# Three buffers for the experts' squared rows, and the last three tasks' outputs row tile by row tile with a bank for each

## The edit

The squared rows (HHI, HLO) and what they are made from (HID, HLOW) get a third buffer each. The "in" of task n+2 now goes ahead of the "out" of task n, and batch 0 ends one place earlier in TASKS. The lists behind "experts n" are thus another sequence, while the written orders that draw on them stay as they are. For the last three tasks, "in" of both remaining tasks goes ahead of the "out" of the task before them, and their outputs are made row tile by row tile. For the last expert of batch 1 each row tile has a bank of its own, and VectorE adds, and takes the statistics of, tiles 0 and 1 together, then 2, then 3, behind all that is left of batch 0; the roots and the scaling come last.

```diff
--- before.py
+++ after.py
@@ -49,8 +49,9 @@
 E_ = 8
 WIDTHS = [256] * 4 + [512] * 4
 LEAD = 9
-END_LEAD = 6
+END_LEAD = 7
 FINISH_PARTS = 6
+TAIL = 3
 UNITS = [(e, k) for e in range(E_) for k in range(WIDTHS[e] // P)]
 NU = len(UNITS)
 LAST = {e: WIDTHS[e] // P - 1 for e in range(E_)}
@@ -161,9 +162,13 @@
 def expert_stages():
 
 
-    out, finish = [("in", 0)], []
+    out, finish = [("in", 0), ("in", 1)], []
     for n, (u, b) in enumerate(TASKS):
-        out += [("in", n + 1)] if n + 1 < len(TASKS) else []
+        if n >= len(TASKS) - TAIL:
+            break
+        out += [("in", n + 2)]
+        out += [("in", n + 3)] if n + 3 == len(TASKS) - 1 else []
         out += [("out", n)] + finish[0:1]
         finish = finish[1:]
         e, k = UNITS[u]
@@ -171,7 +176,8 @@
             out.append(("add", e, b))
         if u == NU - 1:
             finish = finish + [("finish", b, part) for part in range(FINISH_PARTS)]
-    return out + finish
+    return out + finish + [("tail",)] + [("last", part) for part in range(4)]
 
 
 def schedule(kts, engine):
@@ -483,10 +489,12 @@
     XN = prf[:, 0:2048].rearrange("p (t d) -> p t d", t=B * NT)
     KVS = share[:, 3088:3088 + NC * 136].rearrange("p (c v) -> p c v", c=NC)
     qtf = m["qt"][0].rearrange("p a b -> p (a b)")
-    HHI = qtf[:, 0:1024].rearrange("p (r t) -> p r t", r=2)
-    HLO = qtf[:, 1024:2048].rearrange("p (r t) -> p r t", r=2)
-    HLOW = m["mterm"][:, 0:2 * S].rearrange("p (r t) -> p r t", r=2)
-    HID = m["xtf"][:, 0, :, :]
+    mqf = m["mq"][1].rearrange("p i h k -> p (i h k)")
+    HHI = [qtf[:, 0:S], qtf[:, S:2 * S], mqf[:, 0:S]]
+    HLO = [qtf[:, 2 * S:3 * S], qtf[:, 3 * S:4 * S], mqf[:, S:2 * S]]
+    HLOW = [m["mterm"][:, 0:S], m["mterm"][:, S:2 * S], share[:, S:2 * S]]
+    HID = [m["xtf"][:, 0, 0, :], m["xtf"][:, 0, 1, :], share[:, 0:S]]
+    NHID = len(HID)
     RAW = m["tmp"]
     ON = m["tmp"][:, 2:4, :].rearrange("p a (i d) -> p (a i) d", i=2)
 
@@ -517,6 +525,13 @@
 
     def value_tile(j, k):
         return (j * K if K == 2 else 0) + k
+    def y_bank(e, b, i):
+        if (e, b) == (E_ - 1, B - 1):
+            return banks[4 + i][:, 0:D]
+        t = NT * b + i
+        return banks[4 + t // 2][:, (t % 2) * D:(t % 2 + 1) * D]
 
     def qslot(j):
         return j % 2 if K == 2 else 0
@@ -965,18 +980,24 @@
                 def round_hidden(n):
 
                     filled(act, "h", n)
-                    if n >= 2:
-                        act.wait_ge(s["h_split"], n - 1)
-                    act.activation(HID[:, n % 2, :], bank("h", n)[:, :], ACT.Relu).then_inc(s["act_emptied"], 1)
+                    if n >= NHID:
+                        act.wait_ge(s["h_split"], n - NHID + 1)
+                    elif n == NHID - 1:
+                        filled(act, "st", 2 if K == 2 else 2 * B - 1, 1, K - 1, 3)
+                    act.activation(HID[n % NHID], bank("h", n)[:, :], ACT.Relu).then_inc(s["act_emptied"], 1)
                     emptied(act, "h", n)
-                    if n >= 2:
-                        act.wait_ge(s["y_step"], 2 * (n - 1))
+                    if n >= NHID:
+                        act.wait_ge(s["y_step"], 2 * (n - NHID + 1))
+                    elif n == NHID - 1:
+                        filled(act, "qT2", 2 * B - 1, NT - 1)
                     else:
 
                         filled(act, "st", 2 if K == 2 else 2 * B - 1, 1, K - 1, 3)
-                    act.activation(HHI[:, n % 2, :], HID[:, n % 2, :], ACT.Square).then_inc(s["h_high"], 1)
+                    act.activation(HHI[n % NHID], HID[n % NHID], ACT.Square).then_inc(s["h_high"], 1)
 
                 def route(b):
 
@@ -1025,7 +1046,7 @@
                 ins.then_inc(s["dve_step"], 1)
                 dve.wait_ge(s["dve_step"], steps[0])
 
-            def statistics(b, rows=None, tiles=range(NT)):
+            def statistics(b, rows=None, tiles=range(NT), each=False):
 
 
                 counts = []
@@ -1037,8 +1058,8 @@
                         i = tiles[n - 1]
                         ins = dve.bn_stats(m["st"][:, i, :], m["xr"][:, NT * b + i, :])
                 chain(ins)
-                if tiles[-1] == NT - 1:
-                    for i in range(NT):
+                if each or tiles[-1] == NT - 1:
+                    for i in tiles if each else range(NT):
                         ins = dve.bn_aggr(m["mv"][:, i, :], m["st"][:, i, :])
                     chain(ins)
 
@@ -1368,28 +1389,39 @@
                 def hidden_low(n):
 
                     emptied(dve, "h", n)
-                    chain(dve.tensor_tensor(HLOW[:, n % 2, :], HID[:, n % 2, :], HID[:, n % 2, :], ALU.mult))
+                    chain(dve.tensor_tensor(HLOW[n % NHID], HID[n % NHID], HID[n % NHID], ALU.mult))
                     dve.wait_ge(s["h_high"], n + 1)
-                    if n >= 2:
-                        dve.wait_ge(s["y_step"], 2 * (n - 1))
-                    dve.tensor_tensor(HLO[:, n % 2, :], HLOW[:, n % 2, :], HHI[:, n % 2, :].bitcast(F32),
+                    if n >= NHID:
+                        dve.wait_ge(s["y_step"], 2 * (n - NHID + 1))
+                    dve.tensor_tensor(HLO[n % NHID], HLOW[n % NHID], HHI[n % NHID].bitcast(F32),
                                       ALU.subtract).then_inc(s["h_split"], 1)
 
                 def gather_rows(e, b, i):
                     t = NT * b + i
 
-                    dve.wait_ge(s["y_step"], 2 * TASKS.index((UNITS.index((e, LAST[e])), b)) + i // 2 + 1)
+                    if (e, b) == (E_ - 1, B - 1):
+                        dve.wait_ge(s["y_step"], 2 * (len(TASKS) - TAIL) + i + 1)
+                    else:
+                        dve.wait_ge(s["y_step"], 2 * TASKS.index((UNITS.index((e, LAST[e])), b)) + i // 2 + 1)
                     if gathers[0] >= NT:
 
                         dve.wait_ge(s["y_emptied"], gathers[0] - NT + 1)
                     gathers[0] += 1
                     y_read[e, t] = gathers[0]
                     dve.scalar_tensor_tensor(out=m["xr"][:, t, :],
-                                             in0=banks[4 + t // 2][:, (t % 2) * D:(t % 2 + 1) * D],
+                                             in0=y_bank(e, b, i),
                                              scalar=m["comb"][:, t, e:e + 1], in1=m["xr"][:, t, :],
                                              op0=ALU.mult, op1=ALU.add).then_inc(s["y_emptied"], 1)
                     return s["y_emptied"], gathers[0]
+                def last_rows(part):
+                    if part < 3:
+                        statistics(B - 1, lambda i: gather_rows(E_ - 1, B - 1, i), ([0, 1], [2], [3])[part], each=True)
+                    else:
+                        roots()
+                        apply_roots(m["xr"], m["xr"], B - 1, s["out_ready"])
 
                 def gather(e, b):
 
@@ -1441,6 +1473,8 @@
                         hidden_low(*at)
                     elif stage == "add":
                         gather(*at)
+                    elif stage == "last":
+                        last_rows(*at)
                     elif stage == "finish":
                         finish(*at)
 
@@ -1761,20 +1795,45 @@
                                 emptied(pe, *before_y[kk])
                         else:
                             pe.wait_ge(s["pv_emptied"], 8)
+                    alone = (e, b) == (E_ - 1, B - 1)
                     for i in range(NT):
-                        t = NT * b + i
-                        y = banks[4 + t // 2][:, (t % 2) * D:(t % 2 + 1) * D]
-                        if k == 0 and e:
+                        if k == 0 and alone:
+                            if i < 2:
+                                pe.wait_ge(s["y_emptied"], y_read[e, 0] + 2 * i + 2)
+                            else:
+                                pe.wait_ge(s["y_emptied"], y_read[e - 1, b] + 2 * i - 2)
+                        elif k == 0 and e:
 
                             pe.wait_ge(s["y_emptied"], y_read[e - 1, b] + 2 * (i // 2) + 2)
-                        for p, (x_, y_) in enumerate((("H", "H"), ("H", "L"), ("L", "H"))):
-                            ins = pe.matmul(y, {"H": HHI, "L": HLO}[x_][:, n % 2, i * P:(i + 1) * P],
-                                            expert_weights(y_, u)[:, D:2 * D],
-                                            start=(k == 0 and p == 0 and t % 2 == 0),
-                                            stop=(k == LAST[e] and p == 2), skip_group_check=True)
+                        ins = y_rows(n, i)
                         if i % 2:
                             ins.then_inc(s["y_step"], 1)
+                def y_rows(n, i):
+                    u, b = TASKS[n]
+                    e, k = UNITS[u]
+                    alone = (e, b) == (E_ - 1, B - 1)
+                    for p, (x_, y_) in enumerate((("H", "H"), ("H", "L"), ("L", "H"))):
+                        ins = pe.matmul(y_bank(e, b, i), {"H": HHI, "L": HLO}[x_][n % NHID][:, i * P:(i + 1) * P],
```

(20 more changed lines are left out.)

## The program it belongs to

```python
logits = xf @ router_w.T
probs = jax.nn.sigmoid(logits.astype(jnp.float32))
topw, sel = jax.lax.top_k(probs, TOP_K)
topw = topw / (topw.sum(-1, keepdims=True) + 1e-20)
onehot = sel[:, :, None] == jnp.arange(E)[None, None, :]
combine = jnp.sum(topw[:, :, None] * onehot, axis=1)
h = jnp.einsum('td,edw->tew', xf, W1e)
h = jnp.square(jax.nn.relu(h))
y = jnp.einsum('tew,ewd->ted', h, W2e)
out = jnp.einsum('ted,te->td', y, combine)
...
x = _layernorm(x + out, axis=-1)
```

## Baseline

| what | before |
|---|---|
| median of 3 runs | 310.78 us (310.46 to 311.13) |
| the profiled execution, its own time | 310.91 us |
| span of that execution in the profile | 309.1 us |
| granted TensorE clock, mean share of full speed | 0.976 |
| TensorE busy | 282.0 us, 91% of the span |
| VectorE busy | 234.5 us, 76% |
| ScalarE busy | 151.6 us, 49% |
| GpSimd busy | 81.2 us, 26% |
| TensorE's share of the chain that ended last | 68% |

### Its profile

How to read it: one execution, slowest core, us unless ns; L and a number is a source line. 1 busy time by engine, 2 the same in 40 slices (tenths; PEclk the granted TensorE clock), 3 DMA queues, 4 the chain that set the end, 5 groups by cost and what they waited for, 6 DMA issues and landing times.

```text
span 309.1 us, 5458 instructions
## 1 busy us (share of the span) xinstructions
PE 282.0 (91%) x1897; PEld 226.7 (73%) x1897; DVE 234.5 (76%) x600; ACT 151.6 (49%) x279; POOL 81.2 (26%) x110
## 2 busy tenths in 40 slices
PE   4998988989999799999999999999999999999770
PEld 4787776775757455574679788888898899989660
DVE  5988767787988487896498997788577477467975
ACT  3585425343654878849742354344344344434330
POOL 4023372003777944000000003445234241000000
PEclk9999999799879999999999999999999999999997
DMA  6952400000040131100000000221211000000022
GB/s 179 309 160 35 139 0 2 0 0 3 20 140 13 32 106 34 37 1 2 0 0 2 0 3 0 68 71 34 62 44 34 2 0 4 0 0 2 1 72 73
DMA packets 18868, 13.02 MB, mean 42 GB/s; under 512 B 3857, under 2 KB 18705, under 8 KB 18705
## 3 DMA queue, kind: packets, MB, share of 16 engines
q1 hardware_dynamic: 18832, 12.60, 14.0%
HBM read 11.54 MB, written 1.05 MB: 41 GB/s over the span
## 4 chain that ended last, share of the span: by engine, by line
PE 68%; DVE 21%; issue 4%; POOL 2%; ACT 2%; DMA 1%; SPq 0%; DVEq 0%; POOLq 0%; ACTq 0%
PE bank L1467 28%; PE bank L1772 20%; DVE mx L1285 4%; PE bank L1702 4%; PE bank L1673 3%; PE bank L1655 3%; PE bank L1486 3%; PE bank L1610 2%; DVE xr L1388 2%; DVE st L1038 2%; DVE xr L1069 2%; PE bank L1538 2%; PE bank L1741 1%; DVE mterm L1371 1%; DVE xr L1195 1%
## 5 line engine op out<-in xcount | busy, mean ns | idle before, releaser
L971 ACT ACTIVATE xtf<-bank 128x512 f32<-128x512 f32 x48 | 28.7, 599 | 78.1 <-PE bank L1467 78.1
L1371 DVE TENSOR_TENSOR mterm<-xtf 128x512 f32<-128x512 f32 x48 | 35.7, 745 | 35.9 <-ACT xtf L971 35.7
L1285 DVE TENSOR_REDUCE mx<-bank 128x2 f32<-128x512 f32 x64 | 39.7, 684 | 10.3 <-PE bank L1655 10.3
L1772 PE MATMUL bank<-weH,qt 128*128 128x256 f32 x192 | 38.7, 285 | 1.0 <-DVE qt L1376 0.7
L1376 DVE TENSOR_TENSOR qt<-mterm,qt 128x512 fp32r<-128x512 f32 x48 | 34.6, 720 | 1.7
L1772 PEld LDWEIGHTS bank<-weH,qt 128*128 128x128 f32 x192 | 31.4, 190 | 3.3 <-DVE qt L1376 1.8
L979 ACT ACTIVATE qt<-xtf 128x512 fp32r<-128x512 f32 x48 | 30.4, 633 | 1.5
L726 POOL CAST weH<-raw 128x512 fp32r<-128x512 f32 x12 | 9.2, 770 | 81.9 <-PE bank L1772 81.9
L1772 PE MATMUL bank<-weL,qt 128*128 128x256 f32 x96 | 27.1, 282 | 0.0
L1388 DVE SCALAR_TENSOR_TENSOR xr<-bank,comb,xr 128x256 f32<-128x256 f32 x64 | 26.6, 476 | 0.5 <-PE bank L1772 0.4
L951 ACT ACTIVATE pr<-bank 128x512 f32<-128x512 f32 x32 | 16.6, 612 | 6.3 <-PE bank L1673 6.1
(11 more groups left out here) (229 smaller groups left out, 679.6 us busy)
## 6 DMA issues: line engine op xcount, KB each, us to landing
raw<-in_L_ffn_w SPq DMA_DIRECT2D x48, 128.0 KB, 2.2
xr<-in_x SPq DMA_DIRECT2D x8, 128.0 KB, 3.1
mterm<-in_mask_Bx1xSxS_bk SPq DMA_DIRECT2D x1, 1024.0 KB, 6.8
out<-xr SPq DMA_DIRECT2D x4, 256.0 KB, 2.2
raw<-in_L_attn_Wqkv SPq DMA_DIRECT2D x3, 256.0 KB, 3.3
cx<-in_ctx SPq DMA_DIRECT2D x2, 256.0 KB, 6.1
raw<-in_L_xattn_Wk SPq DMA_DIRECT2D x2, 128.0 KB, 6.2
raw<-in_L_xattn_Wv SPq DMA_DIRECT2D x2, 128.0 KB, 6.7
```

Source lines behind the costliest of these rows:

```text
L971: act.activation(HID[:, n % 2, :], bank("h", n)[:, :], ACT.Relu).then_inc(s["act_emptied"], 1)
L1285: dve.tensor_reduce(m["mx"][:, i, first:first + 3:2, 0], bank("smax", j, i, n)[:, :].rearrange("p (h k) -> p h k", h=2), AX.X, ALU.max).th ...
L1371: chain(dve.tensor_tensor(HLOW[:, n % 2, :], HID[:, n % 2, :], HID[:, n % 2, :], ALU.mult))
L1772: ins = pe.matmul(y, {"H": HHI, "L": HLO}[x_][:, n % 2, i * P:(i + 1) * P], expert_weights(y_, u)[:, D:2 * D], start=(k == 0 and p == 0 an ...
```

## Measured

Change in run time: -0.77%.

| what | after | before, same comparison |
|---|---|---|
| median of 6 runs | 308.35 us (307.67 to 309.86) | 311.05 us (310.46 to 311.61) |
| ratio, with its 95% interval | 0.9923 (0.9899 to 0.9946) | 1 |
| the profiled execution, its own time | 307.67 us | 310.91 us |
| its span | 305.8 us | 309.1 us |
| TensorE busy | 280.7 us, 92% | 282.0 us, 91% |

The changed kernel is faster by 0.8%, some 2.4 us by the ratio and 2.7 us by the medians. The forecast was 309.4 us.

The account below looks back on a forecast made before the run. TensorE was taken to set the expert stage's pace, with time won only at its waits or behind its last matmul: 310.8 - 2.3 - 0.5 - 0.5 + 1.9 = 309.4 us, 8 times in 10 between 307.4 and 311.6.

Parts of the forecast that it names:

- the rest of the expert stage: Expert stage outside the named waits: TensorE sets the pace, time is won only where it waits; no gain counted.
- The entrance: Start of the expert stage: task 2's squares delay VectorE's router parts and division, so TensorE waits; 1.9 us more.
- The two waits in the last tasks: TensorE's waits of 1.58 us for a gather and 0.71 us for low squares should both go; 2.3 us less.
- Behind the last matmul: VectorE's 2.85 us from the last matmul to the statistics, shortened by finer tiles; only 0.5 us less counted.
- The small gather waits: Gather waits between 165 and 190 us shrink by perhaps 0.5 us.
- the strongest way to the other side: Entrance delay carries on to the turn of batch 1's rows, 3 us more, end's 0.5 lost: 312.4 us; slower 0.17.

## Afterwards

### Why the prediction had the right side and half the size

The measured gain is 2.7 us in the medians (311.05 to 308.35) and 2.92 us in the traces from the turn of batch 0's normed rows on; forecast were 1.4 us. Its main cause is the end: the inputs of the last two tasks are made first, the outputs are taken row tile by row tile, and batch 0 ends one place earlier in the task order. The last tasks take 9.39 us instead of 11.46 and the stretch behind the last matmul 8.06 instead of 8.79, 2.8 us together. With one input ahead kept up to task 42, and only the end and that one place in the task order changed, the time from that turn to the end fell by 2.87 us. Two inputs ahead through the rest of the expert stage give 0.82 us between the router of batch 1 and task 44, and cost 0.70 us ahead of that router.

The direction came out right, and the mechanism in the terms that were priced. What failed is the sentence that they rest on, that time is won only where TensorE is shown to wait or behind its last matmul: it put the rest of the expert stage at nothing, and that gave 0.82 us. The entrance was priced too high besides. The steps one by one:

- The two waits in the last tasks (forecast: 2.3 us less). Measured 2.07 us. The gather wait of 1.58 us is gone. The other one, 0.71 us, was forecast to vanish and came back as 0.49 us one task earlier: with both inputs made in a row, VectorE has the roots of batch 0, four gathers and the squares of the last task but one behind each other, and is busy for 18.94 of 20 us from 280 to 300 (16.10 before). The step held in kind and was a little too large.
- Behind the last matmul (forecast: 0.5 us less, since VectorE still has batch 0's last parts ahead). Measured 0.73 us, and it takes two changes at once. With the finer tiles but batch 0 ending where it did before, VectorE had 2.3 us of batch 0 ahead of the first gather and not 1.3, and the stretch was 9.05 us, longer than the 8.79 of the kernel before. With batch 0 a place earlier but the old coarse end, it was 8.78 us. With both it was 8.02 to 8.06. What looked like a side effect of the diff, END_LEAD 7 for 6, was worth 1.29 us from task 44 on beside the new end. The prediction put no number on it.
- The entrance (forecast: 1.9 us more). The mechanism was right: VectorE meets the squares of task 2, which come behind ScalarE's last copy, before the router's parts, and TensorE waits 1.14 us at the turn of the attention's rows (forecast 1.2). The wait ahead of the projection was 0.23 us and not 0.6, and with it the term was too large: from the turn of batch 0's normed rows to the projection it took 21.80 us instead of 20.35, a loss of 1.45 us. To the router the loss is 0.70, as the gather waits on the way went from 0.81 us to 0.26. With the router's parts put first again on VectorE the 1.14 us vanished and the router came 1.34 us sooner; with one input ahead up to task 9 and two from there the router came 0.63 us sooner, and the time from the turn to the end was 1.04 us shorter.
- The small gather waits (forecast: 0.5 us less, between 165 and 190 us). This held: three waits of 0.27, 0.54 and 0.27 us became two of 0.26 and 0.28.
- The rest of the expert stage (forecast: nothing). This is the step that failed. The prediction looked for gains only where a row named a wait, and took TensorE at 15.00 us busy in each 15 us from 205 on as full. It was not: five pairs of a task input and an output took 14.48 us in the kernel before and 14.11 us in the changed one, start to start. These are the first matmuls of the input that opens the first pair and of the one behind the fifth, before and then after:

```profile
205.03 0.40 PE L1467 MATMUL bank<-xtH,weH 128*128 128x512 f32 x1
...
219.51 0.39 PE L1467 MATMUL bank<-xtH,wkvH 128*128 128x512 f32 x1
```

```profile
206.53 0.40 PE L1501 MATMUL bank<-xtH,weH 128*128 128x512 f32 x1
...
220.64 0.40 PE L1501 MATMUL bank<-xtH,wkvH 128*128 128x512 f32 x1
```

Some outputs of the kernel before began 0.1 to 0.2 us late and then took 1.52 us instead of 1.43, hidden in the modelled ends of matmuls. This is one of them, from its timeline, with VectorE's squares and GpSimd's work around it:

```profile
191.82 1.29 POOL L727 TENSOR_TENSOR weL<-raw,weH 128x512 fp32r<-128x512 f32 x1
...
192.56 1.11 DVE L1371 TENSOR_TENSOR mterm<-xtf 128x512 f32<-128x512 f32 x1 [1.28 <-ACT xtf L971]
...
193.46 0.68 POOL L726 CAST weH<-raw 128x512 fp32r<-128x512 f32 x1 [0.35 <-PE bank L1772]
...
193.70 0.98 DVE L1376 TENSOR_TENSOR qt<-mterm,qt 128x512 fp32r<-128x512 f32 x1
...
194.74 1.48 PEld L1772 LDWEIGHTS bank<-mq,qt 128*128 128x128 f32 x12 [0.46 <-DVE qt L1376]
```

Beside GpSimd the two steps take 1.11 and 0.98 us, alone 0.69, so the low squares are ready 0.7 us later, and only the weight load shows the wait. With one input ahead that is more than the slack. With GpSimd's low halves cut short in the kernel before, the steps took 0.69 us and the stretch from batch 1's router to task 44 fell from 109.25 to 108.05 us; with two inputs ahead from task 9 on it was 108.03, and in the changed kernel 108.43. The changed kernel still has the slow steps, but squares made a task earlier absorb them:

```profile
193.89 1.30 POOL L742 TENSOR_TENSOR weL<-raw,weH 128x512 fp32r<-128x512 f32 x1
...
194.65 1.08 DVE L1392 TENSOR_TENSOR mterm<-xtf 128x512 f32<-128x512 f32 x1 [1.31 <-ACT xtf L989]
...
195.76 0.98 DVE L1397 TENSOR_TENSOR qt<-mterm,qt 128x512 fp32r<-128x512 f32 x1
...
196.64 1.12 PE L1818 MATMUL bank<-mq,lin 128*128 128x256 f32 x8
```

That output starts right behind the task input at 196.41, with squares that were ready before 193.4.

The Trainium skill, "SBUF — State Buffer", section "SBUF: two separate sides", says that a VectorE instruction with two SBUF inputs and a GpSimd instruction that reads SBUF need the same port pair, held for a whole instruction, while the other one waits. By that rule, the trace agrees: 0.69 us became 1.11 beside a GpSimd step of 1.29 that had begun before it and 0.98 beside its copy of 0.68, and the gathers with one input in PSUM stayed at a mean of 0.47.

What was named as the strongest way to the other side, a second wait at the turn of batch 1's normed rows, did not come: the changed kernel turns them at 177.60 us with no idle time ahead. The time given for it, 312.4 us, leaves out one of its own terms: 309.4 with 3 us more and the 0.5 taken back is 312.9. By terms, forecast against traces: entrance and gather waits +1.4 against +0.70 (taken up to the router of batch 1), the rest of the expert stage 0 against -0.82, the end -2.3 against -2.07, behind the last matmul -0.5 against -0.73, which adds up to -1.4 against -2.92.

Open: what the banks of their own give by themselves was not tried, nor what the one place in the task order does in the kernel before. The Trainium skill, "PSUM — Partial Sum Buffer", section "PSUM bank collisions raise a hardware error", says that TensorE writing and VectorE reading one bank at the same time is an error and not a wait; no run here shows it. By that, reading tile 0 while tile 1 is written needs them in two banks.

### What to carry to other kernels

Compare equal work start to start, and not the busy share: 15.00 us busy of 15 hid a loss of 0.37 us in five pairs of a task input and an output. A deeper lead (inputs made further ahead) pays where the producer's time varies, and here it was better started only after the stage that shares its engines: one input ahead up to task 9 and two from there took 1.04 us less in its trace than two ahead all the way. When the last tasks of a kernel are rearranged, count what the slower engine still has in its queue ahead of them; beside the rearrangement one place in the task order was worth 1.38 us, about as much as the rearrangement without it (1.49 us).

### What the runs showed of the hardware

VectorE's two-input steps over 128x512 took 0.69 us, and up to 1.12 us beside GpSimd's, though the steps themselves were the same. In one execution the granted clock had a mean of 0.57 from 182 to 186 us (0.50, the lower of its two levels, 1.2 GHz, from 183 to 185), with TensorE busy in 3.88 of the 4 us ahead of it and all through it, and full clock from 186 on; the same work came 1.55 us later behind it, more than the 1.34 us that the run was to show. TensorE's twelve output matmuls take 1.43 us start to start in a row, and 1.51 us behind the gather wait at 170.78 us in the kernel before, in addition to the wait itself.
